# Inverse deviations of a two-part graph network as exp(-0.5 ln(var + eps)) on ScalarE, in place of a root there and a reciprocal on VectorE

## The chip, the cores and the metric

One core of one Trainium2 chip runs the whole program. The metric is device microseconds (us) of one execution, as a median over repeated runs; the smaller the better.

## The reference, cut to what matters

Two graph networks follow each other over 6,250 nodes with 64 features and 200,000 edges that are sorted by destination node. Each begins with a layer norm and a ReLU, and adds its result to its input.

```python
h = jnp.maximum(_layernorm(x), 0.0)          # (x - mean) / sqrt(var + 1e-5)
x = x + _L0_gnn_ref(h, ...)                  # h = h @ W_in.T + b_in, then 3 layers of:
    agg   = log(sum over edges into a node of exp(h[src]))
    h_new = concat([h, agg]) @ W_l[i].T + b_l[i]
    h_new = relu((h_new - mu) * rsqrt(var + 1e-5) * gamma_l[i] + beta_l[i])
    h     = 0.5 * h + 0.5 * h_new
h = jnp.maximum(_layernorm(x), 0.0)
x = x + _L1_gnn_ref(h, ...)                  # per edge: 2 x silu MLP, summed per node; then a gated
                                             # update with two more layer norms
```

So there are seven layer norms: one in the set-up, one in each of the three layers, one for the table of node rows that the second network gathers from, and two in the last update. The change touches the first five.

## The kernel before, in words

Nodes lie as 49 tiles of 128 (one node per partition), so a per-node quantity such as a variance is a tile of 128 x 49 (`var`, `rstd`). The core's engines run their own streams, joined by semaphores written out by hand; nothing reorders them.

- **Set-up (0 to about 110 us).** Edges are searched for the windows of 8 nodes, GpSimd gathers them, VectorE (DVE) centres `x` and sums its squares, ScalarE (ACT) takes the root (`sqrt(NORM_IN)`, L931), and `node_phase(G_IN, ...)` turns seven groups of seven tiles through TensorE (PE).
- **Counts (about 110 to 800 us).** One-hot products build for each of 49 node tiles a block of edge counts (128 x 49 x 128), which is stored to HBM, and used at once for the sums of layer 0.
- **Layer 0's tail (`layer_tail(0)`, about 800 to 866 us).** All 49 tiles at once: logarithm of the sums, a product, squares, root (L931 again), reciprocal (L1424), scale and shift.
- **Layers 1 and 2 (about 866 to 1345 us).** For each node tile PE multiplies a count block (loaded again from HBM) by the parts of exp(h): 49 products of 128x192 (L705). Four tiles make a group; group 0 is a single tile, groups 1 to 12 have four. A body `body(l, k)` does the sums of group k while group k-1 is finished: PE does blocks 0, 1, 2, `turn_tiles(k-1)`, in layer 2 also `turn_table(k-2)` (L764), then block 3, `multiply_tiles(k-1)` and in layer 2 `multiply_table(k-2)` (L772). DVE reads the sums (L1589), floors them (L1596), takes the product of group k-1 (L1610), in layer 2 that of the table (L1670), stages group k (L1604, L1605), squares and sums group k-1 (L1620, L1622), forms var + eps (L1623), waits for ACT's root (L1062), takes the reciprocal (L1629), and multiplies by it, by gamma and by beta (L1630 to L1633). In layer 1 it then prepares exp(h) for layer 2 (L1636 to L1646, ACT's Exp at L1074). In layer 2 it goes on with the table's own norm: sum, mean, centre, squares (L1651 to L1622), var + eps (L1623), ACT's root again (L1062), reciprocal (L1662) and the product that stages the table's rows (L1665), for which PE's `turn_table` of the next body waits. Bodies 1 and 2 stand alone, 3 to 11 are a hardware loop, and `last_body` (k = 12) has its own order. `open_layer` starts layer 2's sums as far as layer 1's last groups allow.
- **Messages (about 1350 to 3330 us).** 392 slots of 512 edges: indirect gathers of the table's rows by GpSimd, two SiLU products, a segmented scan on DVE. It begins when the whole table has been written to HBM (`p_tab`).
- **Update (about 3330 to 3514 us).** Sums are fetched, and the gated update with two layer norms is made; these two keep `sqrt` and the reciprocal of `inverse_deviation` (L1216, L1218).

On ACT every function of a kind that the tables then loaded don't hold is preceded by an instruction ACT_TABLE_LOAD, which the compiler places. In the layers `root(n, k)` (L1058 to L1062) counts a semaphore (`alone`) between its wait and its activation, so the load stands behind the wait. The lines of layer 2's body on ACT are: `copy_tiles(k-1)`, `copy_table(k-2)`, `log(k)` (L1044), `tiles_root(k-1)`, `table_root(k-1)` (both L1062).

Of the kernel before, what the change touches and what calls it, by code (L numbers as in the profile page):

```python
# [14 lines left out]
P = 128  # L15
# [70 lines left out]
def build(nc, x_in, dst_in, prev_in, first_in, src_in, rows_in, attr_in, w_in, v_in, out):  # L86
    with ExitStack() as ctx:
# [49 lines left out]
        peak = sb("peak", [P, 4])  # L137
        shift_c = sb("shift_c", [P, D])
        use_counts = sb("use_counts", [P, 1], I32)

# [178 lines left out]
        chain = {t: sem("chain_" + t) for t in ("in", "l", "p", "u", "o", "s", "agg", "way", "next", "tiles")}  # L319
        var_ready, sd_ready = sem("var_ready"), sem("sd_ready")  # L320
        NORM_IN, NORM_L, NORM_P = 1, 2, 2 + LAYERS
# [176 lines left out]
        def _(pool):  # L498
            for t in (ident, neg_ident, shift, wrap):
                pool.memset(t[:, :], 0.0).then_inc(consts, 1)  # L500
            for t in (ones, upto):
                pool.memset(t[:, :], 1.0).then_inc(consts, 1)
            pool.iota(end_idx[:, :], [[P, J]], base=0, channel_multiplier=1).then_inc(ids_ready, 1)
            pool.iota(win_no[:, :], [[WQ, WG]], base=0, channel_multiplier=1).then_inc(ids_ready, 1)
            pool.iota(step_i[:, :], [[P // GE, WT]], base=0, channel_multiplier=0).then_inc(ids_ready, 1)
            pool.iota(iota_i[:, :], [[1, WCOLS]], base=0, channel_multiplier=0).then_inc(ids_ready, 1)
            pool.wait_ge(consts, 6)
            for t, fill, base, pattern in ((ident, 1.0, 0, [[-1, P]]), (neg_ident, -1.0, 0, [[-1, D]]),
# [92 lines left out]
        def _(pe):  # L601
# [35 lines left out]
            pe.wait_ge(loaded, LOADS * DMA)  # L637
            pe.wait_ge(consts, 11)
            def node_starts():
# [275 lines left out]
        def _(act):  # L915
# [13 lines left out]
            def sqrt(n):  # L929
                act.wait_ge(var_ready, n)  # L930
                act.activation(rstd[:, :], var[:, :], ACT.Sqrt).then_inc(sd_ready, 1)  # L931

            def copy_out(e, c):
                act.wait_ge(e.out_free, c + 1)
                for k in range(SLOTS):
                    act.wait_ge(e.back_done, c * SLOTS + k + 1 + SLOTS)
                    act.activation(outrow[:, k, :, :].rearrange("p t f -> p (t f)"), back[k], ACT.Copy)\
                        .then_inc(e.out_ready, 1)
# [9 lines left out]
            for n, g in enumerate(range(DVE_SEARCHES, WG)):  # L948
                act.activation(junk[:, n * ET:(n + 1) * ET], firsts, ACT.Sign, bias=win_after[:, g:g + 1],
                               accum_out=win_tile[:, g:g + 1]).then_inc(win_searched, 1)  # L950
            sqrt(NORM_IN)
            node_phase(G_IN, D, func=ACT.Relu)
# [7 lines left out]
            def layer_product(l):  # L960
                act.wait_ge(floored, l + 1)
                act.activation(ends[:, :, D:P], ends[:, :, D:P], ACT.Ln).then_inc(ln_done, 1)
                node_phase(l * NG + G_LAYER, 2 * D)
                sqrt(NORM_L + l)

            def by_edges():
                def search(j):
                    if j >= 4:
                        act.wait_ge(nodes_searched, j - 3)
                    act.activation(junk[:, (j % 4) * ET:(j % 4 + 1) * ET], firsts, ACT.Sign, bias=after_node[:, j:j + 1],  # L970
                                   accum_out=sign_sum[:, j:j + 1]).then_inc(nodes_searched, 1)

                for j in range(J):
                    search(j)
                with act.Fori(0, LAYERS) as l:
                    with act.Fori(0, NB) as i:
                        c = l * NB + i
                        b = c * SLOTS
                        for k in range(SLOTS):
                            act.wait_ge(e0.fall_done, b + k + 1)  # L980
                            act.activation(bufA[0:D, k, :], bufA[0:D, k, :], ACT.Exp).then_inc(e0.decay_done, 1)
                            act.wait_ge(e0.shift_done, b + k + 1)
                            act.wait_ge(e0.scan_done, b + k + 1)
                            act.activation(bufB[0:D, k, :], xT[k][0:D, :], ACT.Exp).then_inc(e0.term_done, 1)
                        copy_out(e0, c)
                    layer_product(l)
                sqrt(NORM_P)
                node_phase(G_TABLE, D, func=ACT.Relu)
                act.wait_ge(node_product, G_TABLE + NG + 2)
                act.sem_inc(sd_ready, NORM_U - NORM_P - 1)  # L990
                act.sem_inc(node_copied, G_SUM - G_TABLE - NG)

            def by_counts():
# [65 lines left out]
                def root(n, k):  # L1059
                    act.wait_ge(var_ready, n)  # L1060
                    act.sem_inc(alone, 1)
                    act.activation(of_tiles(rstd, k), of_tiles(var, k), ACT.Sqrt).then_inc(sd_ready, 1)  # L1062

# [114 lines left out]
        def _(dve):  # L1178
# [115 lines left out]
            sum_squares(in_link, ybuf[:, :, :], first_squares)  # L1294
            dve.tensor_scalar(var[:, :], var[:, :], 1.0 / D, LN_EPS, ALU.mult, ALU.add).then_inc(var_ready, 1)

# [14 lines left out]
            dve.wait_ge(sd_ready, NORM_IN)  # L1312
            in_link(dve.reciprocal(rstd[:, :], rstd[:, :]))
            dve.wait_ge(loaded, LOADS * DMA)
# [92 lines left out]
            def layer_tail(l):  # L1407
# [4 lines left out]
                def stage_group(g, s):  # L1412
# [7 lines left out]
                           square=(l * NG, ybuf, ends[:, :, D:P]))  # L1420
                dve.tensor_scalar(var[:, :], var[:, :], 1.0 / D, LN_EPS, ALU.mult, ALU.add).then_inc(var_ready, 1)
                link(dve.tensor_scalar(hbuf[:, :, :], hbuf[:, :, :], 0.5, None, ALU.mult))
                dve.wait_ge(sd_ready, NORM_L + l)
                link(dve.reciprocal(rstd[:, :], rstd[:, :]))  # L1424
                scale_by_rstd(link, ybuf[:, :, :], D)
# [9 lines left out]
            def by_edges():  # L1435
# [53 lines left out]
                sum_squares(link, ybuf[:, :, :], wide[:, :, 0:D])  # L1489
                inverse_deviation(link, NORM_P, D)  # L1490
                dve.memset(m_scan[:, SCAN_RING - 1, BE - 1:BE], 0.0).then_inc(e1.scan_begun, 1)
# [7 lines left out]
            def by_counts():  # L1499
# [118 lines left out]
                def mean_squares(link, k):  # L1618
                    y, squared, v = of_tiles(ybuf, k), of_tiles(ends, k)[:, :, 0:D], of_tiles(var, k)
                    link(dve.tensor_tensor(squared, y, y, ALU.mult))  # L1620
                    dve.sem_inc(alone, 1)
                    link(dve.tensor_reduce(v, squared, AX.X, ALU.add))  # L1622
                    dve.tensor_scalar(v, v, 1.0 / D, LN_EPS, ALU.mult, ALU.add).then_inc(var_ready, 1)  # L1623

                def next_h(link, l, k):
                    c, y, h, r = tiles(k)[1], of_tiles(ybuf, k), of_tiles(hbuf, k), of_tiles(rstd, k)
                    dve.wait_ge(sd_ready, NORM_TILES + k if l == 1 else NORM_TILES + LGROUPS + 2 * k)
                    dve.sem_inc(alone, 1)
                    link(dve.reciprocal(r, r))  # L1629
                    link(dve.tensor_tensor(y, y, per_node(r, D), ALU.mult))  # L1630
# [27 lines left out]
                def stage_table(link, k):  # L1658
                    r = of_tiles(rstd, k)
                    dve.wait_ge(sd_ready, NORM_TILES + LGROUPS + 2 * k + 1)  # L1660
                    dve.sem_inc(alone, 1)
                    link(dve.reciprocal(r, r))  # L1662
                    if not isinstance(k, int) or k > 0:
# [167 lines left out]

LAYER_LINKS = 5
BODY_LINKS = 8, 15

# [43 lines left out]
```

## Time and profile before

| | us |
|---|---|
| median of 3 runs | 3527.76 (3525.51 to 3537.59) |
| the profiled execution's own time | 3516.06 |
| its span, first to last instruction | 3514.3 |

| engine | busy us | share of the span |
|---|---|---|
| PE, matmuls | 2964.6 | 84% |
| DVE | 1684.7 | 48% |
| POOL (GpSimd) | 1591.5 | 45% |
| ACT | 1483.7 | 42% |

The table is an average over stages whose limits differ: PE is busy without a gap in layers 1 and 2, while in the messages GpSimd's gathers lead. What the change is worth has to be read stage by stage: which engine's chain ends last there, and which waits lie on it. Rows of the trace start with the time from the span's start and the duration in us; idle time of the engine just before the instruction stands in square brackets with what ended it. A matmul instruction has two rows: the weight load (PEld) and the product (PE). A count "x4" means merged instructions.

### The profile page before, as it was taken

The page shows a single profiled execution, that of the slowest core. Times are in us where ns is not written, and L with a number is a line of the kernel's source. Part 1 is how long each engine was busy: PE and PEld are TensorE (multiplying, and loading weights), DVE is VectorE, ACT ScalarE, POOL GpSimd, SP SyncE. Part 2 cuts the span into 40 slices and gives each one's busy share as a digit, 9 for nine tenths or more (in the row PEclk, how much of TensorE's full clock was granted, in tenths as well). Part 3 has the DMA queues.
Part 4 walks back from the last instruction along what each step waited for, and adds up shares of the span by engine and source line. Part 5 has one row for each costly group of instructions (what it writes and reads, how often), then busy time and mean ns, then how long its engine had stood idle before and what let it go on. Part 6 is the DMA issues. An engine that isn't in the chain of part 4 may idle for free.

```text
span 3514.3 us, 60767 instructions
## 1 busy us (share of the span) xinstructions
PE 2964.6 (84%) x17152; PEld 2078.7 (59%) x17152; DVE 1684.7 (48%) x3909; ACT 1483.7 (42%) x2251; POOL 1591.5 (45%) x1667
## 2 busy tenths in 40 slices
PE   3699999994998995888998888889898988898755
PEld 2577777774998993544554545445455555554454
DVE  7999999996344454222222222222222222222237
ACT  2688888883333222333333333333333333333312
POOL 4000000000000005777777777777777777777642
PEclk8899999997999996887778888887777877778756
DMA  3122222322998993666666666666666666666510
GB/s 118 74 110 116 121 110 110 128 110 111 373 368 317 339 332 93 164 166 159 165 167 166 164 167 163 167 163 165 163 163 163 168 166 164 165 161 166 132 33 18
DMA packets 352595, 577.07 MB, mean 164 GB/s; under 512 B 41980, under 2 KB 248958, under 8 KB 333480
## 3 DMA queue, kind: packets, MB, share of 16 engines
q1 hardware_dynamic: 299576, 467.64, 40.1%
q0 software_dynamic: 52976, 108.89, 14.4%
q8 instruction: 24, 0.39, 0.0%
q14 instruction: 19, 0.16, 0.0%
HBM read 388.48 MB, written 187.88 MB: 164 GB/s over the span
## 4 chain that ended last, share of the span: by engine, by line
POOL 32%; PE 22%; issue 19%; DVE 16%; DMA 7%; DVEq 2%; ACT 1%; POOLq 1%; ACTq 0%; SPq 0%
POOL arena L577 31%; PE ps L705 11%; DVE arena L1561 10%; DMA arena<-p_tab,m_idx 6%; PE ps L874 4%; PE ps L883 2%; DVEq L1561 1%; PE ps L871 1%; PE ps L620 1%; POOL ends L543 1%; DVE arena L1548 1%; PE ps L891 1%; PE ps L608 1%; PE ps L754 1%; DVE ends L1243 1%
## 5 line engine op out<-in xcount | busy, mean ns | idle before, releaser
L577 POOL DMA_INDIRECT arena<-p_tab,m_idx x1568 | 1486.6, 948 | 1766.1 <-issue 1735.6
L1781 DVE TENSOR_TENSOR_SCAN arena<-arena,ps 128x512 f32<-128x512 f32 x392 | 501.7, 1280 | 1044.8 <-ACT ps L1142 936.4
L874 PEld LDWEIGHTS ps<-ident,arena 128*128 128x128 f32 x3136 | 482.5, 235 | 611.9 <-DMA arena<-p_tab,m_idx 435.2
L874 PE MATMUL ps<-ident,arena 128*128 128x128 f32 x3136 | 573.8, 339 | 256.2 <-DMA arena<-p_tab,m_idx 255.9
L1137 ACT ACTIVATE arena<-ps 128x512 f32<-128x512 f32 x392 | 234.1, 597 | 1020.3 <-PE ps L874 1011.9
L883 PE MATMUL ps<-arena,weights 128*128 128x512 f32 x784 | 542.4, 784 | 0.0
L1561 DVE TENSOR_SCALAR arena<-iota_w,arena 128x392 bf16<-128x392 f16 x2156 | 521.5, 321 | 0.0
L722 PE MATMUL ps<-arena 128*128 128x392 bf16 x2352 | 452.2, 335 | 71.4 <-DVE arena L1561 71.0
L871 PE MATMUL ps<-arena,weights 17*128 17x512 f32 x784 | 503.1, 724 | 1.6 <-issue 1.6
L705 PE MATMUL ps<-arena 128*128 128x195 bf16 (+1 forms) x4802 | 435.6, 248 | 32.5 <-DVE arena L1513 31.6
L705 PEld LDWEIGHTS ps<-arena 128*128 128x128 f16 x4802 | 411.9, 98 | 46.5 <-DVE arena L1513 31.7
L891 PEld LDWEIGHTS ps<-ident,arena 128*128 128x128 f32 x1568 | 247.0, 171 | 301.7 <-issue 300.2
L722 PEld LDWEIGHTS ps<-arena 128*128 128x128 bf16 x2352 | 297.4, 144 | 187.5 <-DVE arena L1561 115.1
L1142 ACT ACTIVATE ps<-ps,weights 128x512 f32<-128x512 f32 x392 | 259.5, 662 | 233.7 <-PE ps L883 233.7
L1014 ACT ACTIVATE arena<-ps 128x784 f16<-128x784 f32 x392 | 322.5, 823 | 64.5 <-PE ps L722 61.1
L891 PE MATMUL ps<-ident,arena 128*128 128x128 f32 x1568 | 287.4, 316 | 1.2 <-DVE arena L1781 1.2
L1149 ACT ACTIVATE arena<-ps 128x512 f32<-128x512 f32 x392 | 231.9, 592 | 25.5 <-PE ps L891 24.6
L1768 DVE COPY m_idx<-src_all 128x8 int32 (+1 forms) x192 | 38.6, 201 | 380.9 <-PE ps L874 379.0
L705 PE MATMUL ps<-wide,arena 128*128 128x192 bf16 x2401 | 204.9, 247 | 6.3 <-DMA arena<-count_d 3.6
L705 PEld LDWEIGHTS ps<-wide,arena 128*128 128x128 f16 x2401 | 199.9, 98 | 8.3 <-issue 3.7
L1548 DVE TENSOR_TENSOR arena<-iota_s,arena 128x1536 bf16<-128x1536 bf16 x197 | 188.5, 957 | 0.5 <-PE ps L722 0.5
L871 PEld LDWEIGHTS ps<-arena,weights 17*128 17x128 f32 x784 | 132.3, 210 | 86.6 <-issue 86.6
(225 smaller groups left out, 1635.2 us busy)
## 6 DMA issues: line engine op xcount, KB each, us to landing
arena<-count_d SPq DMA_DIRECT2D x98, 1568.0 KB, 8.6
arena<-keep_d SPq DMA_DIRECT2D x392, 256.0 KB, 4.4
scan_rows<-arena SPq DMA_DIRECT2D x392, 256.0 KB, 2.9
count_d<-arena SPq DMA_DIRECT2D x49, 1568.0 KB, 5.2
arena<-p_tab,m_idx POOLq DMA_INDIRECT x1568
arena<-attr_in SPq DMA_DIRECT2D x392, 34.0 KB
p_tab<-ends SPq DMA_DIRECT2D x12, 256.0 KB, 5.6
xres<-x_in SPq DMA_DIRECT2D x1, 1568.0 KB, 8.1
```

What stands on the lines that cost most here:

```text
L577: pool.indirect_dma_start(m_rows[:, k, t, :], None, p_tab, bass.IndirectOffsetOnAxis(ap=m_idx[:, k, t:t + 1].bitcast(U32), axis=0))\
L705: last = pe.matmul(ps[:, bank, 0:rhs.shape[2]], blocks[block][:, a, :], rhs[:, a, :], start=(a == 0), stop=(a == J - 1), skip_group_check= ...
L722: last = pe.matmul(ps[:, 4 + s, 0:WCOLS], hot_b[q % 2][:, :, s * WT + i], hot_a[:, s, i, :], start=(i == 0), stop=(i == WT - 1))
L871: pe.matmul(x, W("W1e"), m_attr[:, k % ATTR_RING, :], start=True, stop=False, skip_group_check=True)
L874: last = pe.matmul(x[:, t * P:(t + 1) * P], m_rows[:, k, t, :], ident[:, :], start=False, stop=(t == TB - 1), skip_group_check=True)
L883: pe.matmul(m_term[k % TERM_RING], W("W2"), m_hid[:, k % HID_RING, :], start=True, stop=True).then_inc(e1.w2_done, 1)
L891: last = pe.transpose(m_back[k % 2][:, t * P:(t + 1) * P], m_scan[:, k % SCAN_RING, t * P:(t + 1) * P], ident[:, :])
L1014: act.activation(blocks[r][:, :, 2 * m * WD:2 * (m + 1) * WD].rearrange("p a (w d) -> p a w d", w=2), ps[:, two:two + 2, 0:WCOLS].rearrang ...
L1137: act.activation(m_hid[:, k % HID_RING, :], m_in[k % 2], ACT.Silu).then_inc(e1.silu1_done, 1)
L1142: act.activation(m_term[k % TERM_RING], m_term[k % TERM_RING], ACT.Silu, bias=W("b2")).then_inc(e1.silu2_done, 1)
L1561: dve.tensor_scalar(hot_a[:, s, t, :], iota_w[:, :], keyT_a[:, t, bass.ds(w, 1)], None, ALU.is_equal)\
L1781: dve.tensor_tensor_scan(m_scan[:, k % SCAN_RING, :], m_mask[:, k, :], m_term[k % TERM_RING], before, ALU.mult, ALU.add).then_inc(e1.scan_ ...
```

## The change

The five norms of set-up, layers and table are computed by a new function on ACT, in two activations with a wait between them; the scale 1/64 and the added eps move from a DVE instruction into the first activation, and the reciprocals on DVE go. The two norms of the update keep their code. The diff, cut to its core:

```diff
+        eps = sb("eps", [P, 1])
...
-        var_ready, sd_ready = sem("var_ready"), sem("sd_ready")
+        var_ready, log_ready, sd_ready = sem("var_ready"), sem("log_ready"), sem("sd_ready")
...
+            pool.memset(eps[:, :], LN_EPS).then_inc(consts, 1)
...
+            def inverse_norms(n, r, v):
+
+                act.wait_ge(var_ready, n)
+                act.sem_inc(alone, 1)
+                act.activation(r, v, ACT.Ln, scale=1.0 / D, bias=eps[:, 0:1]).then_inc(log_ready, 1)
+                act.wait_ge(log_ready, n)
+                act.sem_inc(alone, 1)
+                act.activation(r, r, ACT.Exp, scale=-0.5).then_inc(sd_ready, 1)
...
-            sqrt(NORM_IN)
+            act.wait_ge(consts, 7)
+            inverse_norms(NORM_IN, rstd[:, :], var[:, :])
...
-                sqrt(NORM_L + l)
+                inverse_norms(NORM_L + l, rstd[:, :], var[:, :])
...
                 def root(n, k):
-                    act.wait_ge(var_ready, n)
-                    act.sem_inc(alone, 1)
-                    act.activation(of_tiles(rstd, k), of_tiles(var, k), ACT.Sqrt).then_inc(sd_ready, 1)
+                    inverse_norms(n, of_tiles(rstd, k), of_tiles(var, k))
...
-            dve.tensor_scalar(var[:, :], var[:, :], 1.0 / D, LN_EPS, ALU.mult, ALU.add).then_inc(var_ready, 1)
-
+            dve.sem_inc(var_ready, 1)
...
-            in_link(dve.reciprocal(rstd[:, :], rstd[:, :]))
...
-                dve.tensor_scalar(var[:, :], var[:, :], 1.0 / D, LN_EPS, ALU.mult, ALU.add).then_inc(var_ready, 1)
+                dve.sem_inc(var_ready, 1)
                 link(dve.tensor_scalar(hbuf[:, :, :], hbuf[:, :, :], 0.5, None, ALU.mult))
                 dve.wait_ge(sd_ready, NORM_L + l)
-                link(dve.reciprocal(rstd[:, :], rstd[:, :]))
...
-                    link(dve.tensor_reduce(v, squared, AX.X, ALU.add))
-                    dve.tensor_scalar(v, v, 1.0 / D, LN_EPS, ALU.mult, ALU.add).then_inc(var_ready, 1)
+                    dve.tensor_reduce(v, squared, AX.X, ALU.add).then_inc(var_ready, 1)
...
                     dve.wait_ge(sd_ready, NORM_TILES + k if l == 1 else NORM_TILES + LGROUPS + 2 * k)
-                    dve.sem_inc(alone, 1)
-                    link(dve.reciprocal(r, r))
...
                     dve.wait_ge(sd_ready, NORM_TILES + LGROUPS + 2 * k + 1)
-                    dve.sem_inc(alone, 1)
-                    link(dve.reciprocal(r, r))
```

The compiled programs differ in more than these lines, since the compiler places the table loads anew. The order on ACT in the loop body of layer 2, from `log(k)` to the end of the body; first before (L1044 is the logarithm of the sums, L1062 the two roots):

```order
L1044 ACT_TABLE_LOAD
L1044 ACTIVATE ends<-ends 128x4x64
L1060 ISA
L1062 ISA [waits var_ready]
L1062 ACT_TABLE_LOAD
L1062 ACTIVATE rstd<-var 128x4
L1060 REGISTER_ALU
L1062 ACTIVATE rstd<-var 128x4 [waits var_ready]
```

and in the changed program (L1056 is the logarithm of the sums, L939 and L942 the Ln and the Exp of `inverse_norms`):

```order
L1056 ACT_TABLE_LOAD
L1056 ACTIVATE ends<-ends 128x4x64
L937 ISA
L939 ISA [waits var_ready]
L939 ACTIVATE rstd<-var,eps 128x4
L942 ACT_TABLE_LOAD [waits log_ready]
L942 ACTIVATE rstd<-rstd 128x4
L937 REGISTER_ALU
L939 ACT_TABLE_LOAD [waits var_ready]
L939 ACTIVATE rstd<-var,eps 128x4
L942 ACT_TABLE_LOAD [waits log_ready]
L942 ACTIVATE rstd<-rstd 128x4
```

Two table loads became four: the first Ln has none of its own, and the second norm, which had none, has two, both behind waits.

The order on ACT in layer 2's `last_body`, before, from its first root on (L1050 and L1057 are copies of turned tiles and table rows):

```order
L1062 ACTIVATE rstd<-var 128x4 [waits var_ready]
L1044 ACT_TABLE_LOAD [waits floored]
L1044 ACTIVATE ends<-ends 128x4x64
L1062 ACT_TABLE_LOAD [waits var_ready]
L1062 ACTIVATE rstd<-var 128x4
L1050 ACTIVATE stageT<-ps 128x512 [waits node_product,node_turned]
L1057 ACTIVATE stageT<-ps 64x512 [waits table_product,table_turned]
L1062 ACTIVATE rstd<-var 128x4 [waits var_ready] x2
```

and in the changed program, the same up to the copies and then the first of the last two norms:

```order
L939 ACT_TABLE_LOAD [waits var_ready]
L939 ACTIVATE rstd<-var,eps 128x4
L942 ACT_TABLE_LOAD [waits log_ready]
L942 ACTIVATE rstd<-rstd 128x4
L1056 ACT_TABLE_LOAD [waits floored]
L1056 ACTIVATE ends<-ends 128x4x64
L939 ACTIVATE rstd<-var,eps 128x4 [waits var_ready]
L942 ACT_TABLE_LOAD [waits log_ready]
L942 ACTIVATE rstd<-rstd 128x4
L1062 ACTIVATE stageT<-ps 128x512 [waits node_product,node_turned]
L1069 ACTIVATE stageT<-ps 64x512 [waits table_product,table_turned]
L939 ACT_TABLE_LOAD [waits var_ready]
```

The last two norms follow one another in the same four steps each, so two loads became eight here. Over the whole program the executed table loads go from 75 to 92: 62 of the 75 were in layers 1 and 2 (38 and 24), now 80 are (28 and 52); the set-up has one more, and two loads for Exp ahead of the parts of exp(h) are gone.

The order on DVE at the end of the loop body of layer 2, from the reduction of the table's squares to the product that stages the table's rows, before:

```order
L1622 TENSOR_REDUCE var<-ends 128x4 [waits chain_tiles]
L1187 REGISTER_ALU
L1623 TENSOR_SCALAR var<-var 128x4 [waits chain_tiles]
L1660 REGISTER_ALU
L1662 RECIPROCAL rstd<-rstd 128x4 [waits sd_ready]
L1187 REGISTER_ALU
L1665 TENSOR_TENSOR stage<-ybuf,rstd 128x4x64 [waits table_turned,chain_tiles]
```

and in the changed program, from the centring on:

```order
L1660 TENSOR_TENSOR ybuf<-ybuf,mean 128x256 [waits chain_tiles]
L1197 REGISTER_ALU
L1628 TENSOR_TENSOR ends<-ybuf 128x4x64 [waits chain_tiles]
L1197 REGISTER_ALU
L1630 TENSOR_REDUCE var<-ends 128x4 [waits chain_tiles]
L1665 REGISTER_ALU
L1668 TENSOR_TENSOR stage<-ybuf,rstd 128x4x64 [waits table_turned,sd_ready]
```

Two small instructions are gone between the reduction and the product, which now waits for ACT itself.

## Rows read from the trace of the kernel before

**Rows 1.** The page, part 4: lines on the chain that ended last.
```profile
POOL arena L577 31%; PE ps L705 11%; DVE arena L1561 10%; DMA arena<-p_tab,m_idx 6%; PE ps L874 4%; PE ps L883 2%; DVEq L1561 1%; PE ps L871 1%; PE ps L620 1%; POOL ends L543 1%; DVE arena L1548 1%; PE ps L891 1%; PE ps L608 1%; PE ps L754 1%; DVE ends L1243 1%
```
**Rows 2.** Windows of layers 1 and 2: length, busy PE, PEld, DVE, ACT, POOL, PEclk, DMA, GB/s.
```profile
866.00:1072.00 206.00, 206.00 (x2433) 205.62 (x2432) 78.47 (x234) 65.35 (x96) 0.00 (x0) 0.99 0.93 356
1132.00:1304.00 172.00, 172.00 (x1982) 170.14 (x1982) 88.30 (x255) 40.30 (x64) 0.00 (x0) 1.00 0.90 339
```
**Rows 3.** Timeline, one loop body of layer 2: start, duration, engine, line, instruction, [idle before].
```profile
1164.41 0.44 PEld L764 LDWEIGHTS ps<-ident,stage 128*64 128x64 f32 x4
...
1173.65 0.42 DVE L1622 TENSOR_REDUCE var<-ends  x1 [0.23 <-DVE ends L1620]
...
1176.42 0.42 DVE L1630 TENSOR_TENSOR ybuf<-ybuf,rstd  x1
...
1180.68 0.42 DVE L1622 TENSOR_REDUCE var<-ends  x1
...
1181.13 0.17 DVE L1623 TENSOR_SCALAR var<-var  x1
...
1181.43 0.21 ACT L1062 ACTIVATE rstd<-var  x1 [5.45 <-DVE var L1623]
1181.78 0.18 DVE L1662 RECIPROCAL rstd<-rstd  x1 [0.47 <-ACT rstd L1062]
1181.99 0.42 DVE L1665 TENSOR_TENSOR stage<-ybuf,rstd 128x256 f32 x1
...
1183.51 0.44 PEld L764 LDWEIGHTS ps<-ident,stage 128*64 128x64 f32 x4
```
**Rows 4.** Lines of ACT, by form: count, busy us, mean ns; idle before.
```profile
L1142 ACT ACTIVATE ps<-ps,weights 128x512 f32<-128x512 f32 x392 | 259.5, 662 | 233.7 <-PE ps L883 233.7
L1137 ACT ACTIVATE arena<-ps 128x512 f32<-128x512 f32 x392 | 234.1, 597 | 1020.3 <-PE ps L874 1011.9 <-issue 8.5
```
**Rows 5.** Timeline from layer 1's last bodies to layer 2's first.
```profile
1076.17 0.97 PEld L754 LDWEIGHTS ps<-weights,stageT 128*128 128x128 f32 x8 [0.38 <-ACT stageT L1050]
...
1078.35 0.42 DVE L1622 TENSOR_REDUCE var<-ends 128x4 f32<-128x256 f32 x1 [0.15 <-DVE ends L1620]
...
1080.95 0.43 DVE L1630 TENSOR_TENSOR ybuf<-ybuf,rstd 128x256 f32<-128x256 f32 x1
...
1084.87 0.42 ACT L1044 ACTIVATE ends<-ends 128x256 f32<-128x256 f32 x1
1085.30 1.28 ACT L1074 ACT_TABLE_LOAD   x1
...
1086.35 0.63 PE L746 MATMUL ps<-ident,stage 128*128 128x128 f32 x4 [1.65 <-DVE stage L1605]
...
1086.81 3.55 PE L705 MATMUL ps<-wide,arena 128*128 128x192 bf16 x41
...
1108.42 6.30 PE L705 MATMUL ps<-wide,arena 128*128 128x192 bf16 x49 [3.57 <-DMA arena<-count_d]
```
**Rows 6.** Timeline, the end of layer 2.
```profile
1317.53 0.36 DVE L1589 TENSOR_REDUCE ends<-ps 128x64 f32<-128x192 f32 x1 [0.87 <-PE ps L705]
...
1318.39 0.42 DVE L1610 TENSOR_TENSOR ybuf<-ps,rowvec 128x256 f32<-128x256 f32 x1 [0.51 <-PE ps L754]
...
1322.95 0.36 DVE L1589 TENSOR_REDUCE ends<-ps 128x64 f32<-128x192 f32 x1 [0.40 <-PE ps L705]
...
1340.92 0.61 PEld L764 LDWEIGHTS ps<-ident,stage 128*64 128x64 f32 x4 [7.61 <-issue]
```
**Rows 7.** Timeline, set-up: the root and its reciprocal.
```profile
27.93 0.25 ACT L931 ACTIVATE rstd<-var 128x49 f32<-128x49 f32 x1 [16.46 <-DVE var L1295]
...
32.52 0.46 DVE L1313 RECIPROCAL rstd<-rstd 128x49 f32<-128x49 f32 x1
```
**Rows 8.** Timeline, layer 0's tail: the root and the first product with it.
```profile
836.85 0.24 ACT L931 ACTIVATE rstd<-var 128x49 f32<-128x49 f32 x1 [3.45 <-DVE var L1421]
...
839.05 3.43 DVE L1221 TENSOR_TENSOR ybuf<-ybuf,rstd 128x3136 f32<-128x3136 f32 x1
```

More of the change, by code:

```diff
@@ L506, in _ @@
             pool.iota(iota_i[:, :], [[1, WCOLS]], base=0, channel_multiplier=0).then_inc(ids_ready, 1)
-            pool.wait_ge(consts, 6)
+            pool.wait_ge(consts, 7)
             for t, fill, base, pattern in ((ident, 1.0, 0, [[-1, P]]), (neg_ident, -1.0, 0, [[-1, D]]),
@@ L637, in _ @@
             pe.wait_ge(loaded, LOADS * DMA)
-            pe.wait_ge(consts, 11)
+            pe.wait_ge(consts, 12)
             def node_starts():
@@ L986, in by_edges @@
                     layer_product(l)
-                sqrt(NORM_P)
+                inverse_norms(NORM_P, rstd[:, :], var[:, :])
                 node_phase(G_TABLE, D, func=ACT.Relu)
@@ L1489, in by_edges @@
                 sum_squares(link, ybuf[:, :, :], wide[:, :, 0:D])
-                inverse_deviation(link, NORM_P, D)
+                dve.sem_inc(var_ready, 1)
+                dve.wait_ge(sd_ready, NORM_P)
                 dve.memset(m_scan[:, SCAN_RING - 1, BE - 1:BE], 0.0).then_inc(e1.scan_begun, 1)
@@ L1829, in _ @@
             dve.tensor_tensor(xres[:, :, :], upd, hbuf[:, :, :], ALU.add).then_inc(y_ready, 1)
-LAYER_LINKS = 5
-BODY_LINKS = 8, 15
+LAYER_LINKS = 4
+BODY_LINKS = 6, 11
 def kernel(**inputs):
```

## The prediction
> **What bounds the kernel now.** I read the chain that ended last first. It names GpSimd's gathers of the message stage (31%) and then PE's sums at L705 (11%) [rows 1]; no line of a norm is in it, so any gain or loss has to be looked for in the stages that hold the norms. The windows come next. [...] There a norm costs nothing as long as DVE's and ACT's chain stays ahead of PE. How far ahead it is has to be read from the timeline of one body: `turn_table` starts at 1164.41 and at 1183.51, a period of 19.10 us, and the DVE product it waits for ends at 1181.99 + 0.42 = 1182.41 [rows 3]. Between those two lie 1.10 us; some 0.11 of it is the signal's way to PE, so the slack is 0.99 us. Outside these loops the norms stand in the open in four places: set-up, layer 0's tail, the passage from layer 1 to layer 2, and the end of layer 2, where PE waits 7.61 us for the table's last rows [rows 6].
>
> **What a norm costs.** I count from the end of the reduction that gives the sum of squares to the start of the first product with the result.
> Before, with a load of the root's table: 1078.35 + 0.42 = 1078.77 to 1080.95, 2.18 us [rows 5]; the loop's first norm, where register instructions stand between, 1174.07 to 1176.42, 2.35 us [rows 3]. Before, with the root's table still there: 1181.10 to 1181.99, 0.89 us [rows 3]. In that one var + eps ends at 1181.30 and the root starts at 1181.43, so a signal from DVE to ACT takes 0.13; the root ends at 1181.64 and the reciprocal (0.18) starts at 1181.78, so one back takes 0.14 [rows 3].
> After, the Ln takes the root's 0.21 us plus what a bias read per partition costs: 662 - 597 = 65 ns at 512 columns [rows 4], so 0.27 to 0.30, and I take 0.30. The Exp takes 0.21. ACT's wait for its own Ln has no row with a semaphore; the nearest is the Ln of the sums and the load behind it, 1084.87 + 0.42 = 1085.29 to 1085.30 [rows 5]. So it lies between 0.01 and 0.13 (a signal between engines); I take 0.03, as the engine signals itself. A load is 1.28 in every row.
> So a norm whose Ln finds its table: 0.13 + 0.30 + 0.03 + 1.28 + 0.21 + 0.14 = 2.09 us. One whose Ln must load too: 3.37 us. The orders show which is which: the first Ln after the logarithm of the sums has no load, every Exp behind an Ln has one, every Ln behind an Exp has one.
> [...]
>
> **Part by part.**
> *Set-up.* Two loads and two activations follow the reduction: ACT had the variance at 27.93 and DVE takes the result at 32.52 [rows 7]. From some 27.7 the new chain needs 0.13 + 1.28 + 0.34 + 0.03 + 1.28 + 0.25 + 0.14 = 3.45 us, to 31.2; DVE's work on the windows hides it with 1.3 us to spare. DVE loses the reciprocal (0.46) from a stretch in which it leads: **-0.5 us**. Were the cover gone, it would be +0.8 at most.
> *Layer 0's tail.* The Ln has its table. From about 836.65 (the variance is there 0.19 sooner) 0.34 + 0.03 + 1.28 + 0.25 + 0.14 ends at 838.7, while DVE halves h (to 838.4 now); the product came at 839.05 [rows 8]. **-0.3 us** (0 to -0.5).
> *Layer 1's bodies.* One load goes (the Exp for h finds its table), the norm is as long as before within 0.1 us. PE has no gap there [rows 2]: **0**.
> *Layer 1 to layer 2.* Body 11's Exp for h no longer loads its table (1.28, as group 11's at 1085.30 [rows 5]), so ACT copies the turned tiles sooner and PE's wait of 0.38 before 1076.17 goes [rows 5]: -0.38. The norms of groups 11 and 12 come after an Exp and need both loads: 2 x (3.37 - 2.18) = +2.38. The Exp of group 12 no longer loads: -1.28. The chain is DVE, ACT and PE in turn, with nothing to hide in; behind it the load of a count block is waited for (3.57 us before 1108.42 [rows 5]), but PE's work on that chain frees its buffer, so the delay passes through. **+0.7 us**.
> *Layer 2's loop.* First norm of a body: 2.09 + 0.17 for the register instructions against 2.35, -0.09. Second norm: 3.37 against 0.89, +2.48. The table's rows are staged 2.39 us later; the slack is 0.99, so PE waits 1.40 us in `turn_table`. The wait comes again in every body, since PE works in order: block 3 follows, and DVE can't start the next body before block 3's sums. Bodies 3 to 11 wait so: 9 x 1.40 = **+12.6 us**. With the Ln at 0.27 it is 1.34, with 0.13 for ACT's own wait (two of them) 1.60: 12.1 to 14.4.
> *End of layer 2.* DVE enters the last body 2.39 us late. It had idled 0.87 + 0.51 us at its last reads and product, so 1.0 is left; the norm of group 11 adds 2.48; an idle 0.40 before the last read goes [rows 6]. The table norm of group 11 lies behind the logarithm of group 12 (its Ln has a table) and DVE stages group 12 meanwhile: 0. The two norms of group 12 add 2.48 each. What is late next is the table's last rows in HBM, and with them every gather. 1.0 - 0.4 + 3 x 2.48 = **+8.0 us**.
> *The rest.* The eps fill on GpSimd is one small instruction at the start, hidden under DVE's wait for the first load. The messages and the update keep their code and shift as a whole; the SiLU table's load is hidden under the table's store as before.
>
> **Sum.** -0.5 - 0.3 + 0.7 + 12.6 + 8.0 = +20.5 us. The profiled execution took 3516.06 us, so it would take 3536.6. The median of the runs shown lies 11.7 us above it, at 3527.76; I put the sum on the median: **3548 us**, 0.6% slower. About 0.3% (10.6 us) is what a measurement of this kernel tells from no change.
>
> **The rivals.**
> *One table for Ln and Exp (not slower).* If the table loaded for the Ln also held the Exp, no norm would load behind its Ln, and the layers would load next to nothing. A norm would take 0.13 + 0.30 + 0.03 + 0.21 + 0.14 = 0.81 us. Set-up stays at -0.5, layer 0's tail gives -0.7 (DVE's halving of h then ends last), the loops 0 (PE has no gap), the passage -4.3 (the PE wait of 1.65 [rows 5] and, behind the next product, 1.37 and 1.28), the end about -1: -6.5 us, 3521 us, within 0.3%. It decides at the load with the wait on `log_ready`: only if that instruction is not executed. Against it stand the orders of the changed program, which show that load at each norm. [...] 3%.
> *Layer 2 hides the delay.* If PE's slack were above 2.39 us rather than 0.99, the loop would cost 0 and only the passage and the end remain: about +7, 3535 us, within 0.3%. For it: ends of matmuls are modelled. Against: 1183.51 and the product's end are starts and ends of plain instructions [rows 3]. 11%.
> *The clock falls.* PE would idle 1.4 us in each 20.5. After 1.65 us of idling 41 products took 3.55 us, 87 ns each; after 3.57 us 49 took 6.30, 129 ns each [rows 5]. If block 3 ran like that after each wait, 9 x 2.1 = +19 more: 3567 us. 8%.
> *A load costs its double.* [...] 4%.
>
> **How the numbers follow.** The forecast gets 74%, and the rivals 3, 11, 8 and 4. The range from 3534 to 3567 takes in the forecast with its bounds (12.1 to 14.4 for the loop, some 5 us for the scatter of the median, which ran from 3525.51 to 3537.59 before), the hidden loop and the clock; outside are one table and the double load. Slower by over 0.3%: the forecast less some 4 for scatter, the clock and the double load, 82%. Within 0.3%: 16%. Faster: 2%, a part of the one-table case.
>
> **What would show it.** In the changed profile: 92 table loads of 1.28 us; two behind each wait of the table's norm in layer 2; PE's `turn_table` with an idle of about 1.4 us put down to DVE's staging product, and a period of 20.5 us in place of 19.10; layer 2's first sums under 1 us later against layer 1's end; GpSimd's first gather of the table some 20 us later. If the period stays at 19.1 the slack was misread; if loads behind `log_ready` are missing the price of a norm was; if block 3 is longer than 4.2 us the clock was; if PE shows gaps in layer 1, a wait there was overlooked.

## The result and the profile after

The changed kernel took 3546.14 us (median of 20 runs, 3531.46 to 3557.55), the kernel before 3527.99 (20 runs, 3513.04 to 3537.72): ratio 1.0049, 95% interval 1.0031 to 1.0066, **slower by 0.5%**. The forecast was 3548, with a range of 3534 to 3567. The profiled execution took 3548.08 us, its span 3546.3.

The times of every kernel here, whatever its norms, lie in groups some 12 and 22 us above its lowest ones, and the profiled execution of before is of the lowest, that of after of the middle group. In the traces PE's speed in set-up makes most of this difference (last section), and layer 1's first block of sums starts at 865.82 us before and at 877.59 after. So I measure each stage from that block on, and set-up and layer 0's tail by short distances of their own. These are the rows of PE that bound the stages, of before and then of after: layer 1's first sums, the first turn of the table, the turn in the last loop body of layer 2, and, for before, the last turn (that of after stands below):
```profile
865.82 18.56 PE L705 MATMUL ps<-arena 128*128 128x192 bf16 x196 [31.60 <-DVE arena L1513]
...
1127.31 0.27 PE L764 MATMUL ps<-ident,stage 128*64 128x128 f32 x1
...
1298.22 0.60 PE L764 MATMUL ps<-ident,stage 128*64 128x128 f32 x4
...
1340.95 1.03 PE L764 MATMUL ps<-ident,stage 128*64 128x128 f32 x4 [7.34 <-DVE stage L1665]
```
```profile
877.59 18.45 PE L707 MATMUL ps<-arena 128*128 128x192 bf16 x196 [31.39 <-DVE arena L1521]
...
1138.94 0.27 PE L766 MATMUL ps<-ident,stage 128*64 128x128 f32 x1
...
1322.16 0.60 PE L766 MATMUL ps<-ident,stage 128*64 128x128 f32 x4 [1.23 <-DVE stage L1668]
```

The chain that ended last names the same lines as before, but for the smallest [rows 1]; no line of a norm is in it:
```profile
POOL arena L579 30%; PE ps L707 11%; DVE arena L1569 10%; DMA arena<-p_tab,m_idx 6%; PE ps L876 4%; PE ps L885 2%; PE ps L622 2%; PE ps L873 2%; DVEq L1569 1%; POOL ends L545 1%; DVE arena L1556 1%; PE ps L893 1%; PE ps L610 1%; PE ps L756 1%; PE ps L724 1%
```
The windows of layer 1 and of layer 2's loop (length, busy PE, PEld, DVE, ACT, POOL, then PEclk, DMA share, GB/s), which answer to [rows 2]:
```profile
890.00:1090.00 200.00, 200.00 (x2385) 199.86 (x2383) 76.88 (x215) 55.86 (x99) 0.00 (x0) 1.00 0.95 368
1144.00:1329.00 185.00, 174.14 (x1988) 170.30 (x1987) 80.91 (x218) 69.84 (x100) 0.00 (x0) 1.00 0.86 318
```
Layer 1 still has no gap. In layer 2, PE, which was never idle before, stands for 10.86 of 185 us at an unchanged granted clock of 1.00.

The groups of instructions show the three largest of 92 executed loads (before 75); L942 is the load in front of the Exp of a norm, L939 that in front of its Ln, L1056 that of the logarithm of the sums:
```profile
L942 ACT ACT_TABLE_LOAD x41 | 52.6, 1283 | 4.2
L1056 ACT ACT_TABLE_LOAD x24 | 30.8, 1283 | 103.9 <-DVE ends L1604 103.9
L939 ACT ACT_TABLE_LOAD x17 | 21.8, 1283 | 86.0 <-DVE var L1630 68.3 <-issue 17.7
```
One loop body of layer 2 in the timeline answers to [rows 3]:
```profile
1199.22 0.60 PE L766 MATMUL ps<-ident,stage 128*64 128x128 f32 x4 [1.23 <-DVE stage L1668]
1199.65 4.21 PE L707 MATMUL ps<-wide,arena 128*128 128x192 bf16 x49
...
1208.37 0.42 DVE L1630 TENSOR_REDUCE var<-ends  x1 [0.24 <-DVE ends L1628]
...
1209.01 0.30 ACT L939 ACTIVATE rstd<-var,eps  x1 [2.38 <-DVE var L1630]
1209.41 1.28 ACT L942 ACT_TABLE_LOAD   x1
1210.70 0.21 ACT L942 ACTIVATE rstd<-rstd  x1
1211.03 0.42 DVE L1635 TENSOR_TENSOR ybuf<-ybuf,rstd  x1 [2.04 <-ACT rstd L942]
...
1215.29 0.42 DVE L1630 TENSOR_REDUCE var<-ends  x1
1215.82 1.28 ACT L939 ACT_TABLE_LOAD   x1 [4.91 <-DVE var L1630]
1217.12 0.30 ACT L939 ACTIVATE rstd<-var,eps  x1
1217.52 1.28 ACT L942 ACT_TABLE_LOAD   x1
...
1218.81 0.21 ACT L942 ACTIVATE rstd<-rstd  x1
...
1219.05 0.43 DVE L1668 TENSOR_TENSOR stage<-ybuf,rstd 128x256 f32 x1 [3.33 <-ACT rstd L942]
...
1219.71 0.60 PE L766 MATMUL ps<-ident,stage 128*64 128x128 f32 x4 [1.23 <-DVE stage L1668]
```
The first norm, one load, takes 1208.79 to 1211.03, 2.24 us (before 2.35). The second, two loads, takes 1215.71 to 1219.05, 3.34 us (before 0.89). PE's `turn_table` now waits for DVE's staging product in each body, and the period, 1199.22 to 1219.71, is 20.49 us in place of 19.10. The row puts 1.23 us of that down to the wait; the other 0.16 is overlap that is lost, since before the turn's products began 0.16 us ahead of the end of those in front of them (1183.62, against 1183.18 + 0.60 at L746). Nine times 0.16 is also what lies between the 10.86 us of idle and the 12.3 us by which the loop grew.

The passage from layer 1 to layer 2 [rows 5], and the end of layer 2 [rows 6], in the timeline; the first row is of before and stands beside the one at 1113.10:
```profile
1100.77 2.81 PE L705 MATMUL ps<-wide,arena 128*128 128x192 bf16 x32 [2.78 <-DVE wide L1646]
```
```profile
1087.53 1.03 PE L756 MATMUL ps<-weights,stageT 128*128 128x64 f32 x8
...
1098.78 0.63 PE L748 MATMUL ps<-ident,stage 128*128 128x128 f32 x4 [2.80 <-DVE stage L1613]
...
1113.10 4.41 PE L707 MATMUL ps<-wide,arena 128*128 128x192 bf16 x32 [2.68 <-DVE wide L1651]
...
1120.49 5.86 PE L707 MATMUL ps<-wide,arena 128*128 128x192 bf16 x49 [2.81 <-DMA arena<-count_d]
...
1342.51 1.11 PE L756 MATMUL ps<-weights,stageT 128*128 128x64 f32 x8 [1.08 <-ACT stageT L1062]
...
1372.66 1.03 PE L766 MATMUL ps<-ident,stage 128*64 128x128 f32 x4 [11.85 <-DVE stage L1668]
```
The wait of 0.38 at L756 is gone and that of 1.65 at L748 has become 2.80, as the terms of the passage had it. The 32 products that wait for VectorE's last parts of exp(h) start 235.51 us after layer 1's first sums, 234.95 before: the norms of the passage cost 0.56. The 49 products behind the wait for the count block's load start after 242.90 us, 242.60 before, so 0.30 of it is left; PE came to that wait 1.06 us later, and the wait shrank from 3.57 to 2.81. Those 49 products then took 5.86 us, 6.30 before, with a granted clock of 0.71 from 1120.5 to 1126.3 us, and of 0.65 from 1108.4 to 1114.7 before; so 0.30 became -0.14. At the end of layer 2 PE waits 11.85 us for the table's last rows (7.34 before, in the row of the same product). ACT's copies of turned tiles now queue behind an Exp (at 1341.76, the copy at 1341.87), and PE waits for one of them at 1342.51, a wait that I had not listed.

The first products with the results in set-up [rows 7] and in layer 0's tail [rows 8]:
```profile
32.37 1.15 DVE L1323 TENSOR_TENSOR stage<-ybuf,rstd 128x448 f32<-128x448 f32 x2
...
850.81 3.42 DVE L1231 TENSOR_TENSOR ybuf<-ybuf,rstd 128x3136 f32<-128x3136 f32 x1 [0.32 <-ACT rstd L942]
```
From the end of the reduction set-up's product came after 4.71 us (27.66 to 32.37), 5.33 before. Layer 0's came 2.97 us after the start of its last reduction (847.84), 3.19 before.

The sum by stages, after less before:

| stage | predicted | measured |
|---|---|---|
| set-up's norm | -0.5 | -0.62 |
| layer 0's tail | -0.3 | -0.22 |
| layer 1 and passage (first sums to first turn of the table, 261.35 for 261.49) | +0.7 | -0.14 |
| layer 2's loop (first turn to the turn in the last loop body, 183.22 for 170.91) | +12.6 | +12.31 |
| end of layer 2 (to the last turn, 50.50 for 42.73) | +8.0 | +7.77 |
| sum | +20.5 | +19.1 |

From the last turn to the first gather stand 9.74 us for 8.56, not a cost of the norms: the experiment that has the old norms in layers 1 and 2 took 9.81. The median moved by 18.2 us.

### The profile page after: what moved, and what is told of

It reads as the page before. It is cut to its first block, busy times and chain, and to the rows that moved or that the text cites. A ratio compares the mean times of both kernels' runs of the same rounds, so it can differ in the third digit from the quotient of the medians.

```text
span 3546.3 us, 60696 instructions
## 1 busy us (share of the span) xinstructions
PE 2951.5 (83%) x17152; PEld 2078.4 (59%) x17152; DVE 1669.8 (47%) x3827; ACT 1515.9 (43%) x2309; POOL 1589.4 (45%) x1668
## 4 chain that ended last, share of the span: by engine, by line
POOL 31%; PE 23%; issue 18%; DVE 16%; DMA 7%; DVEq 2%; ACT 1%; POOLq 1%; ACTq 0%; SPq 0%
POOL arena L579 30%; PE ps L707 11%; DVE arena L1569 10%; DMA arena<-p_tab,m_idx 6%; PE ps L876 4%; PE ps L885 2%; PE ps L622 2%; PE ps L873 2%; DVEq L1569 1%; POOL ends L545 1%; DVE arena L1556 1%; PE ps L893 1%; PE ps L610 1%; PE ps L756 1%; PE ps L724 1%
## 5 line engine op out<-in xcount | busy, mean ns | idle before, releaser
L876 PEld LDWEIGHTS ps<-ident,arena 128*128 128x128 f32 x3136 | 479.2, 234 | 632.4 <-DMA arena<-p_tab,m_idx 466.2
L876 PE MATMUL ps<-ident,arena 128*128 128x128 f32 x3136 | 569.7, 337 | 286.7 <-DMA arena<-p_tab,m_idx 286.5
L873 PE MATMUL ps<-arena,weights 17*128 17x512 f32 x784 | 489.3, 706 | 1.4 <-issue 1.4
L893 PEld LDWEIGHTS ps<-ident,arena 128*128 128x128 f32 x1568 | 242.3, 168 | 297.3 <-issue 295.8
L893 PE MATMUL ps<-ident,arena 128*128 128x128 f32 x1568 | 281.8, 311 | 1.0 <-DVE arena L1784 0.9
L1159 ACT ACTIVATE arena<-ps 128x512 f32<-128x512 f32 x392 | 231.5, 591 | 21.9 <-PE ps L893 20.5
```

Source lines behind the costliest of these rows:

```text
L873: pe.matmul(x, W("W1e"), m_attr[:, k % ATTR_RING, :], start=True, stop=False, skip_group_check=True)
L876: last = pe.matmul(x[:, t * P:(t + 1) * P], m_rows[:, k, t, :], ident[:, :], start=False, stop=(t == TB - 1), skip_group_check=True)
L893: last = pe.transpose(m_back[k % 2][:, t * P:(t + 1) * P], m_scan[:, k % SCAN_RING, t * P:(t + 1) * P], ident[:, :])
```

## The experiments

The theory: a norm costs what its loads on ScalarE make it late, and lateness costs only what goes beyond the 0.99 us that PE has in each body of layer 2. The rivals: the new instructions and waits cost by themselves; every load costs alike; the loads hold something that PE or VectorE needs.

**One table for all.** The load is put by hand at the head of ScalarE's program; the rest is the changed kernel:
```
+            act.add_instruction(mybir.InstLoadActFuncSet(act_func_set_id=6, name=nc.get_next_instruction_name(),
+                                                         engine=mybir.EngineType.Activation))
             act.sem_inc(node_copied, 2)
```

 Theory (the loads behind the waits are the whole cost): some 7 executed table loads in place of 92, no load between an Ln and its Exp; the second norm of a layer-2 body takes 0.85 to 0.95 us in place of 3.34, the table's rows are staged inside PE's slack of 0.99 us, PE's wait in turn_table is gone, the period of the loop is 19.10 us; layer 2's first block to the table's last turn takes some 231 us in place of 252 (232.5 before the change); the passage from layer 1 to layer 2 is about 4 us shorter than before the change; the whole about 6.5 us below the kernel before (ratio 0.998), some 25 below the change. Rival (the new instructions themselves, the wait of ScalarE for its own Ln and the Exp behind it, cost the time): loads gone but a second norm above 1.9 us and a period of 20 us or more.

Measured: 3522.80 us, ratio to before 0.9980 (0.9958 to 1.0002); 8 executed loads, none at a changed norm (two stand at the roots of the update).
```profile
1206.05 0.42 DVE L1632 TENSOR_REDUCE var<-ends  x1
1206.59 0.30 ACT L939 ACTIVATE rstd<-var,eps  x1 [4.92 <-DVE var L1632]
1207.01 0.21 ACT L942 ACTIVATE rstd<-rstd  x1
1207.24 0.43 DVE L1670 TENSOR_TENSOR stage<-ybuf,rstd 128x256 f32 x1 [0.78 <-ACT rstd L942]
...
1210.28 0.60 PE L766 MATMUL ps<-ident,stage 128*64 128x128 f32 x4
```
The norm takes 0.77 us (1206.47 to 1207.24), less than the 0.85 to 0.95 expected, PE's wait is gone, and the next turn starts at 1229.38: a period of 19.10. The instructions, the waits and their order are those of the change; only the loads are missing, and with them the whole loss. The rival of the new instructions falls.

**The table's norm as before, the others new.** `table_root` and `stage_table` go back to the root; `tiles_root` keeps `inverse_norms`:
```
                 def root(n, k):
+                    act.sem_inc(log_ready, 1)
+                    act.wait_ge(var_ready, n)
+                    act.sem_inc(alone, 1)
+                    act.activation(of_tiles(rstd, k), of_tiles(var, k), ACT.Sqrt).then_inc(sd_ready, 1)
+
+                def log_exp(n, k):
                     inverse_norms(n, of_tiles(rstd, k), of_tiles(var, k))
...
-                    root(NORM_TILES + k if l == 1 else NORM_TILES + LGROUPS + 2 * k, k)
+                    log_exp(NORM_TILES + k if l == 1 else NORM_TILES + LGROUPS + 2 * k, k)
...
+                        link(dve.tensor_reduce(v, squared, AX.X, ALU.add))
+                        dve.tensor_scalar(v, v, 1.0 / D, LN_EPS, ALU.mult, ALU.add).then_inc(var_ready, 1)
...
+                    link(dve.reciprocal(r, r))
```

> The change, but the table's norm in layer 2 has its root, scaling and reciprocal back; the norms of h keep Ln and Exp. Per loop body of layer 2 there are 3 loads (before the change 2, with it 4). Theory (only lateness beyond a slack of 0.99 us costs): the second norm takes about 2.18 us, 1.29 over before, less the 0.1 that the first norm gains: 1.2 late, so PE waits about 0.2 us in turn_table and the period is 19.3 us (19.2 to 19.5); first block of layer 2 to the table's last turn +2 for the loop and +5.6 for the end against before, about 240 us; whole about +7 us (ratio 1.002). Rival (each added load costs alike, wherever it stands, some 18 us for 17 loads): half of the change's stall, a period of 19.8 us and 6 us more in the loop.

Measured: 3536.84 us, ratio 1.0023 (1.0000 to 1.0045). One body:
```profile
1218.61 0.42 DVE L1637 TENSOR_REDUCE var<-ends  x1
...
1219.34 1.28 ACT L1075 ACT_TABLE_LOAD   x1 [5.11 <-DVE var L1638]
1220.63 0.21 ACT L1075 ACTIVATE rstd<-var  x1
...
1221.20 0.42 DVE L1680 TENSOR_TENSOR stage<-ybuf,rstd 128x256 f32 x1
...
1221.86 0.60 PE L766 MATMUL ps<-ident,stage 128*64 128x128 f32 x4
```
The norm takes 2.17 us, 1.28 more than before; the next turn starts at 1241.19, a period of 19.33. The loop grew by 2.07 us and the end by 5.40, where 2 and 5.6 were expected; the rival of equal loads wanted 6 in the loop.

**The norms of h as before, the table's new.** The same edit at the other norm, `tiles_root` and `next_h`.

> The change, but the norms of h in layers 1 and 2 have the root, scaling and reciprocal back; the table's norm keeps Ln and Exp. Theory (the stall is the table norm's alone): second norm 3.34 us with two loads, the loop's period 20.5 to 20.6 us as with the change, PE's wait in turn_table 1.2 to 1.5 us; the passage from layer 1 to layer 2 as before the change (49.9 us from layer 1's last block to layer 2's first, with the change 50.3); the end of layer 2 about +5.7 in place of +8 against before; whole about +18 us against before. Rival (both norms share the stall): a period near 19.8 us.

Measured: 3547.41 us, ratio 1.0059 (1.0037 to 1.0082). PE's turn, in the timeline:
```profile
1240.82 0.60 PE L766 MATMUL ps<-ident,stage 128*64 128x128 f32 x4 [1.31 <-DVE stage L1680]
```
The next starts at 1261.39: a period of 20.57. The loop grew by 13.10 us and the end by 5.53. The stall is the table norm's alone; Ln and Exp for h even save 0.1 us a body.

**A delay without a load.** The kernel before, with copies between the wait and the root:
```
                 def table_root(k):
-                    root(NORM_TILES + LGROUPS + 2 * k + 1, k)
+                    n = NORM_TILES + LGROUPS + 2 * k + 1
+                    act.wait_ge(var_ready, n)
+                    for i in range(12):
+                        act.activation(spare[:, 32 * i:32 * (i + 1)], weights[:, 0:32], ACT.Copy)
+                    root(n, k)
```

> The kernel before the change, with twelve copies of 32 columns to a scratch buffer on ScalarE between the wait for the table norm's variance and its root; no load is added. With 0.2 us for each (as Exp's 0.21 on 128x4) the table's rows are some 2.4 us late, d. Theory: PE's wait in turn_table and the longer period are d less 0.99: for d = 2.4 a period of 20.5 us; the end of layer 2 +3, whole about +15.7 us. Rival (it is the loads that stall, not the lateness: they hold something that PE or VectorE also needs): a period of 19.1 to 19.4 us in spite of d.

Measured: 3537.11 us, ratio 1.0019 (0.9995 to 1.0043). One body:
```profile
1223.12 1.54 ACT L1072 ACTIVATE spare<-weights 128x32 f32<-128x32 f32 x12 [5.35 <-DVE var L1628]
1224.57 0.19 ACT L1063 ACTIVATE rstd<-var  x1
...
1225.12 0.43 DVE L1670 TENSOR_TENSOR stage<-ybuf,rstd 128x256 f32 x1
...
1225.82 0.60 PE L765 MATMUL ps<-ident,stage 128*64 128x128 f32 x4 [0.24 <-DVE stage L1670]
```
The delay missed its size: the twelve copies, 0.21 us each, overlap and take 1.54 us, not 2.4, so the norm takes 2.24 us (1222.88 to 1225.12) and the delay d is 1.35. The rule itself held: 1.35 less 0.99 is 0.36, and the period is 1225.82 to 1245.29, 19.47, which is 0.37 over 19.10. The end grew by 2.80 us, about twice d, where little more than one d had been expected. No load was added, so it is lateness that stalls PE; the rival that loads hold something falls.

**A delay below the slack.** The same with one copy of 448 columns.

> The kernel before the change, with one copy of 448 columns to a scratch buffer on ScalarE between the wait for the table norm's variance and its root, no load added. The nearest row has 597 ns for a 512-column copy of the messages, so the root is some 0.5 us late, d. Theory (PE has a slack of 0.99 us in each layer-2 body, and only what goes beyond it costs): d is hidden, the period stays 19.10 us, no wait of PE in turn_table; at the end of layer 2 one d in the open, about +0.5 us (the table norm of group 12; group 11's is hidden); whole within 0.1% of before. Rival (there is no slack; each delay of the table's rows passes through in part, as it did by 0.16 of d with twelve copies): 19.2 us or more.

Measured: 3530.54 us, ratio 1.0001 (0.9976 to 1.0026). One body:
```profile
1214.02 0.58 ACT L1072 ACTIVATE spare<-weights 128x448 f32<-128x448 f32 x1 [5.36 <-DVE var L1628]
...
1215.05 0.42 DVE L1670 TENSOR_TENSOR stage<-ybuf,rstd 128x256 f32 x1
...
1216.30 0.60 PE L765 MATMUL ps<-ident,stage 128*64 128x128 f32 x4
...
1343.07 1.03 PE L765 MATMUL ps<-ident,stage 128*64 128x128 f32 x4 [1.29 <-DVE stage L1670]
```
The norm takes 1.27 us (1213.78 to 1215.05), d is 0.38, and the next turn starts at 1235.40: 19.10, no wait. The end grew by 0.88 us, not 0.5: group 11's table norm is not hidden as I had it (PE waits 1.29 us for its rows at 1343.07, 0.54 before). From the turn before to that one the time grew by 0.51 us, with twelve copies by 1.47: all of d in both, and 0.1 more.

**Only set-up and layer 0's tail new.** Both edits of the second and third experiment together.

> The change with root, scaling and reciprocal back in all norms of layers 1 and 2: only the set-up's norm and that of layer 0's tail are left as Ln and Exp. Theory (these two are hidden or a small gain): loop period 19.10 us, layer 1's last block to layer 2's first 49.9 us, first to last turn of the table 213.6 us, all as before the change; the set-up's first product 0.6 us sooner than before, layer 0's product 0.3 sooner after its reduction; whole -0.8 us, inside what the timing can tell. Rival (a part of the change's loss lies in set-up or in layer 0's tail): 2 us or more of the loss left before layer 1's first sums.

Measured: 3526.33 us, ratio 1.0009 (0.9982 to 1.0036). Period 19.10; first to last turn of the table 213.27 us for 213.64. Set-up's product came 4.70 us after its reduction, 0.63 sooner than before, layer 0's 2.98 after the start of its last one, 0.21 sooner. The whole does not show -0.8, as expected; nothing of the loss lies here.

**One table once more**, for its interval.

> The same kernel as the first experiment, for its interval, which there reached from 0.9958 to 1.0002. Theory: 5 to 7 us below the kernel before, as its trace lost 5.7 us between layer 1's first sums and the first gather of the table; ratio 0.9982 to 0.9986 with an interval of about 0.2% to either side. Rival (the gain in the layers is given back in the message stage): ratio 1.000.

Measured: 3520.95 us, ratio 0.9984 (0.9960 to 1.0007). From layer 1's first sums to the first gather 476.29 us against 483.69 before, -7.4, where the first such run had -5.7; they differ in the passage (-5.94 and -4.08), for the most part in the 49 products behind the count block's load, which took 5.46 and 7.01 us. By time alone the two series don't part this version from the kernel before, since both intervals reach 1; against the changed kernel's 3546.14 it is 25 us faster, and was 23 in the first experiment.

## Why the prediction was right

**The price of a norm.** Predicted 2.09 (2.26 in the loop's first norm) and 3.37; measured 2.24 and 3.34. Two small errors offset each other: ScalarE's wait for its own Ln is 0.10 (1217.42 to 1217.52), not 0.03, and VectorE's product follows the Exp by 0.03 (1219.02 to 1219.05), not 0.14, in the second norm.

**The loop.** The step that carried the forecast was to read 0.99 us of slack from the timeline instead of summing up loads. The runs give a straight line behind a threshold. The table's rows are late by the second norm's price less 0.89, and 0.11 less where the first norm is new:

| kernel | late | longer period | difference |
|---|---|---|---|
| one copy | 0.38 | 0.00 | |
| table's norm as before | 1.17 | 0.23 | 0.94 |
| twelve copies | 1.35 | 0.37 | 0.98 |
| the change | 2.34 | 1.39 | 0.95 |
| norms of h as before | 2.44 | 1.47 | 0.97 |

So the slack is 0.94 to 0.98 us. A part of what lacks to 0.99 is the signal's way to PE: in the changed kernel the staging product ends at 1219.48 and the turn's weight load starts at 1219.68, 0.20 us, where I had put 0.11 (the way of the last turn before: its product ends at 1340.81 and its weight load starts at 1340.92). Nine waits were predicted and nine are in the trace; the first is the shortest, 0.98.

**The end of layer 2** was right in size, 7.77 for 8.0, with two small misses that offset each other in part: 3.26 for 3.1 up to the turn of group 11's rows, 4.51 for 4.96 behind it. PE has a wait for a copy in the first part that I had not listed. And the 0 for group 11's table norm came out for another reason than I gave. Nothing hides it, as the two delays show; it costs the same in both kernels, since it has one load in either: 2.17 us before (1326.24 to 1328.41), 2.05 after (1353.55 to 1355.60).

**The passage** is the term that missed: +0.7 predicted, -0.14 measured. The chain of the norms was nearly right, 0.56 for 0.7. The step "PE's work on that chain frees its buffer, so the delay passes through" failed: the count block's load landed only 0.30 us later. The rest, 0.44, is the length of the 49 products behind that wait, 5.86 us for 6.30, for which the prediction had no term; in the two runs of the same kernel with one table that length differed by 1.55 us, so a change of 0.7 can't be told behind that block in one trace.

**Set-up and layer 0's tail** came out as forecast, -0.62 for -0.5 and -0.22 for -0.3. In the tail the halving of h ends at 838.52 (836.73 + 1.79), not at 838.4; the forecast does not rest on it.

**The median.** That the difference of the medians, 18.2, comes so near to the sum is in part luck. The 20 times of after leave a hole from 3535.6 to 3544.7 us just below the median, and with two of the upper times below the hole the median would have been under 3536. The nine times below that hole have a median of 3535.0, the seven of before below 3517 one of 3515.5: 19.5 apart, for a sum of 19.1.

**The rivals.** *One table for Ln and Exp*: wrong for the program as changed, as 41 of 41 norms have a load between Ln and Exp. Its price was about right: of the -6.5 us predicted -5.3 lie between layer 1's first sums and the first gather, where -5.7 and -7.4 were measured. *The clock falls*: not in the loop, the granted clock of layer 2 stayed 1.00, and block 3's 49 products behind the wait (1199.65) take 4.21 us, as they did before without a wait (1164.95). *A load costs its double*: no. A load starts 0.10 us after the Ln's end (1209.31 to 1209.41), lasts 1.28, and the Exp starts 0.01 us after its end (1210.69 to 1210.70). No run shows a second cost of a load, which the 4% for this rival and the 82% for a slower kernel count with; in its place the runs showed 3.34 us for a norm with two loads, where two loads at 1.28 gave 3.37.

## What to carry to other kernels

Where one engine is always busy, read from the timeline how long the operand it needs has been waiting for it: up to that slack (0.94 to 0.98 us here) a dearer helper step cost nothing, beyond it every tenth cost a tenth, once per body. Before a root is split into Ln and Exp, look in the compiled program at which table each activation loads: the same two instructions were a loss with a load between them (ratio 1.0049) and no loss with one table loaded for both (0.9980 and 0.9984). Compare traces stage by stage from a common event, since a stage that runs at two speeds can shift all later times by as much as the change does: 12 us here, for a change of 19.

## What the runs showed of the hardware that I had not expected

In set-up, windows of 40 to 50 us, before and then after (columns as above), PE is busy throughout and the granted clock is 1.00 in both, yet one finishes 84 products and the other 46:
```profile
40.00:50.00 10.00, 10.00 (x84) 9.11 (x84) 4.50 (x8) 3.58 (x4) 7.56 (x8) 1.00 0.31 90
```
```profile
40.00:50.00 10.00, 10.00 (x46) 8.52 (x45) 2.79 (x6) 1.82 (x2) 7.56 (x9) 1.00 0.30 93
```
The products there are the same in both kernels: fourteen at L620 (L622) took 1.77 us before and 3.25 after. Nor does the column tell the speed later in set-up: it says 0.50 before (70 to 80 us) and 1.00 after (80 to 90) while the turns at L654 (L656) run, which take 0.39 us each in both. Of the nine profiled executions two, of before and of the table norm's root, have layer 1's first sums at 865 us, six at 877 to 880, and one, the twelve copies, at 887.70. That one was slower in layer 0's tail too: from 800 to 840 us its mean granted clock was 0.71, where after had 0.87, with 187 products for 212. What sets the speed is open.
